# Direct stacks at a row step of seven, a banded load in four pieces, six gated-product tiles and a mix by head pairs in a fused embedding, attention and expert block

## The chip, the core and the metric

The kernel runs on one core of a Trainium2 chip (trn2). The metric is the device time of one launch in microseconds (us). The kernel before took 1214.71, 1216.16 and 1226.27 us in three runs, median 1216.16. The profile is of one further execution, which took 1225.52 us with a span of 1223.7 us.

## The reference, cut to what matters

There are eight samples. Each has 256 image tokens of 4 heads by 64 features and 128 text tokens, together 384 rows of 256.

```python
# token mix, per sample (n): 256 rows, 4 heads of 64
q, k, v = x @ Wq + bq, x @ Wk + bk, x @ Wv + bv           # per head
num = exp(w_bias * mask) @ (exp(k) * v);  den = exp(w_bias * mask) @ exp(k)
h   = layernorm((sigmoid(q) * num / den) @ out_w + out_b + x) * ln_g + ln_b
h   = concat([h, W_E[x_txt] * 16])                         # 384 rows of 256
# attention with relative keys and values in a window of +-4, 16 heads of 16
a   = layernorm(h);  q, k, v = a @ Wq + bq, a @ Wk + bk, a @ Wv + bv
w   = softmax(q @ k.T + band(q @ rel_k))
h   = h + (w @ v + band_of(w) @ rel_v) @ Wo + bo
# 8 experts of 256 hidden units, all computed, weighted by a router
x2  = layernorm(h);  r = router(sigmoid(x2 @ Wr))          # zone, top 2, normalise
out = h + sum_e r[e] * ((silu(x2 @ Wg[e]) * (x2 @ Wu[e])) @ Wd[e])
```

## The kernel before, in words

Every engine runs the same list of named steps, made by `schedule`, and each step does that engine's part of it (`rounds`). A pass works on two samples: the mix and attention of sample b and the experts of sample b-1. Sample 0 is a pass without experts (with the one-time setup and the splitting of the expert weights), then come seven passes with both (b = 1 to 7; a loop of six and one more), then the experts of sample 7 alone.

The steps of a pass, in order. **Mix**: `residual` (the output projection of the sample before, L925), `mix_in` (keys and values L716, queries L721: one matmul for each head and row tile, over 64 feature rows and a row of ones for the bias), `turn_x2`, `mix_sums` (L732, L739; DVE forms the quotient with a reciprocal of 512 columns, L1179), `router` (L941), `mix_out` (L751 output product, L754 the identity that adds x and the bias, head by head), `mix_norm`, `router_rank`, `norm_stats`, `router_pick`, `turn_norm` (the normalisation of DVE L1160 and the transposes of PE L696). **Projections**: `project_qk` (L780), `project_rel` (L789), `project_v` (L799). Queries and keys are held as sums of three bf16 parts. Six slots of parts are stacked on the 128 rows of `q_st` and `k_st`, so that one matmul forms all six products. Each part first goes to DRAM (`d_parts`, L598) and from there, by row, to its slot (L603, row step of eight). Relative logits go to DRAM as a band (L614) and come back whole (L630). **First pass** (`maxima`, 24 items of two tiles): PE forms scores and adds the band (L820, L828), DVE takes row maxima (L1266), ACT turns the band head pair by head pair (L1054). **Second pass** (`attend`, 24 items): scores again (L868), DVE adds the band (L1287), ACT takes exponentials (L1076), POOL copies out windows (L1539), PE multiplies by the values (L885). **Out**: `turn_outputs`, `turn_attn`, `turn_weights`, `rel_values`.

Between these steps PE gets expert work: for each of 8 experts two gate tiles and two up tiles (L954, six matmuls each, which can be cut in two halves) and three down tiles (L975). The gate goes through ACT (`silu`, L1115), the product of gate and up is a DVE step (`hidden`, L1408, into `hT`, a ring of three tiles), and the down result is added by DVE (`accumulate`, L1420). One PSUM bank each holds gate and up, and there is one `silu` tile: an up tile waits for the `hidden` of the tile before it, and `silu` waits for it too. The numbers in `FILL_MIX`, `FILL_NEGATE`, `FILL_OUT` and `PER_ITEM` say how many pieces follow each step. DVE's `hidden` steps stand in DVE's own in-order list wherever the schedule has put them.

In sample 0, POOL splits the gate and up weights into two parts (L1508, L1511) after SP's loads of them (L581), which SP issues behind the loads of `k_st`; POOL's windows (L1539) stand behind that in its list.

## Time and profile before

| what | value |
|---|---|
| runs | 1214.71, 1216.16, 1226.27 us |
| profiled execution | 1225.52 us, span 1223.7 us |
| PE busy / DVE / ACT / POOL | 84% / 61% / 37% / 20% of the span |
| granted TensorE clock, mean | 0.94 of 2.4 GHz |
| instructions | 16778 |
| DMA | 87.87 MB, 96963 packets |

The page gives one execution. Busy PE time includes pipelined overlap, so the order of instructions in the timeline tells more than the shares: a start time in it minus the start before it is what the work between them cost. In brackets stands how long an engine was idle before a row, and what it waited for.

### The profile page before, as it was taken

To read this page: it belongs to the slowest core of one execution; us is meant where nothing else is said; L and a number is where in the kernel's file an instruction comes from. 1 tells how busy PE (TensorE), PEld (TensorE's weight loads), DVE (VectorE), ACT (ScalarE), POOL (GpSimd) and SP (SyncE) were. 2 spreads that over 40 slices of the span, in tenths; PEclk is the share of its full clock that TensorE was granted. 3 is DMA by queue.
4 is the path that set the end of the run, shared out by engine and by line. 5 is a ranking of instruction groups with operands and counts; after the bars stand their busy time and mean duration, and the time that the engine had idled before them with its cause. 6 is when DMAs were issued, how large, how long until landed. Compare 5 with 4: busy or idle time off the path is not lost.

```text
span 1223.7 us, 16778 instructions
## 1 busy us (share of the span) xinstructions
PE 1033.1 (84%) x5668; PEld 747.0 (61%) x5668; DVE 749.9 (61%) x1605; ACT 450.2 (37%) x651; POOL 242.5 (20%) x262
## 2 busy tenths in 40 slices
PE   5446689879898899988998798988999888998798
PEld 4211278627785387735886277754877367862687
DVE  4456365874668556674658746685467846497343
ACT  1234412472234622454124722345224531337211
POOL 4248220041200402022200412013020313004000
PEclk9667899999999989989899999999899999999899
DMA  5395205402082102702054020812027020621100
GB/s 144 129 232 161 40 5 158 85 10 58 0 207 43 38 19 68 172 10 44 14 161 80 10 57 7 214 30 40 18 78 163 10 52 5 183 60 28 27 1 13
DMA packets 96963, 87.87 MB, mean 72 GB/s; under 512 B 67282, under 2 KB 85075, under 8 KB 95091
## 3 DMA queue, kind: packets, MB, share of 16 engines
q1 hardware_dynamic: 96524, 86.24, 28.6%
q0 software_dynamic: 384, 1.05, 0.3%
q8 instruction: 17, 0.28, 0.1%
q14 instruction: 38, 0.30, 0.1%
HBM read 60.35 MB, written 26.92 MB: 71 GB/s over the span
## 4 chain that ended last, share of the span: by engine, by line
PE 33%; issue 24%; DVE 19%; DMA 9%; SPq 5%; ACT 5%; POOL 4%; POOLq 0%; DVEq 0%; ACTq 0%
PE S L954 9%; DMA k_st<-d_parts 6%; PE S L975 5%; SPq L603 4%; DVE maxima L1266 4%; PE S L885 4%; PE S L868 4%; DVE S L1287 3%; PE S L780 3%; PE S L820 3%; ACT scratch L1076 3%; PE S L696 2%; DMA txt_row<-in_L_txt_W_E,txt_idx 1%; DVE res L1420 1%; DVE hT L1408 1%
## 5 line engine op out<-in xcount | busy, mean ns | idle before, releaser
L1539 POOL TENSOR_TENSOR bands<-scratch,one 64x432 f32<-64x432 f32 x128 | 119.2, 931 | 516.0 <-ACT scratch L1076 510.4
L1115 ACT ACTIVATE silu<-S 128x384 f32<-128x384 f32 x128 | 62.9, 491 | 373.8 <-PE S L954 306.6
L975 PE MATMUL S<-w_d,hT 128*128 128x256 f32 x768 | 185.7, 386 | 1.5 <-DVE hT L1408 0.7
L1266 DVE TENSOR_REDUCE maxima<-S 128x2 f32<-128x768 f32 x192 | 174.1, 949 | 18.2 <-PE S L828 16.5
L1287 DVE TENSOR_TENSOR S<-S,bands 64x144 f32<-64x144 f32 x384 | 154.4, 402 | 44.9 <-PE S L868 34.1
L1076 ACT ACTIVATE scratch<-S 128x768 f32<-128x768 f32 x192 | 155.4, 811 | 60.3 <-DVE S L1287 46.4
L975 PEld LDWEIGHTS S<-w_d,hT 128*128 128x128 f32 x768 | 144.0, 192 | 22.9 <-issue 2.3
L820 PE MATMUL S<-k_st,q_st 128*128 128x384 bf16 x384 | 107.6, 336 | 46.8 <-DMA k_st<-d_parts 28.7
L1408 DVE TENSOR_TENSOR hT<-silu,S 128x384 f32<-128x384 f32 x128 | 70.6, 552 | 103.5 <-PE S L954 96.9
L868 PE MATMUL S<-q_st,k_st 128*128 128x384 bf16 x384 | 98.4, 357 | 39.0 <-ACT scratch L1076 37.7
L868 PEld LDWEIGHTS S<-q_st,k_st 128*128 128x128 bf16 x384 | 25.7, 99 | 130.6 <-ACT scratch L1076 97.8
L1420 DVE SCALAR_TENSOR_TENSOR res<-S,wgt,res 128x256 f32<-128x256 f32 x168 | 74.1, 478 | 40.8 <-PE S L975 40.8
L820 PEld LDWEIGHTS S<-k_st,q_st 128*128 128x128 bf16 x384 | 37.6, 98 | 99.3 <-issue 38.7
L1054 ACT ACTIVATE scratch<-scratch 128x816 bf16<-128x816 bf16 x56 | 92.6, 1700 | 14.9 <-DMA scratch<-d_band_t 14.9
L885 PE MATMUL S<-scratch,v_one 128*17 128x384 f32 x768 | 84.5, 525 | 12.4 <-ACT scratch L1076 12.3
L954 PE MATMUL S<-x_hi,wu_hi 128*128 128x384 f32 x256 | 74.0, 371 | 19.0 <-DVE hT L1408 19.0
L828 PE MATMUL S<-scratch,ident_b 128*128 128x132 bf16 (+1 forms) x384 | 86.0, 225 | 0.0
L954 PE MATMUL S<-x_hi,wg_hi 128*128 128x384 f32 x256 | 78.2, 387 | 0.0
L954 PE MATMUL S<-x_lo,wg_hi 128*128 128x384 f32 x256 | 74.0, 353 | 0.0
L954 PE MATMUL S<-x_lo,wu_hi 128*128 128x384 f32 x256 | 72.1, 350 | 0.0
L954 PE MATMUL S<-x_hi,wu_lo 128*128 128x384 f32 x256 | 67.0, 343 | 0.0
L954 PE MATMUL S<-x_hi,wg_lo 128*128 128x384 f32 x256 | 66.3, 341 | 0.0
(167 smaller groups left out, 1482.0 us busy)
## 6 DMA issues: line engine op xcount, KB each, us to landing
bands<-d_band_s SPq DMA_DIRECT2D x16, 864.0 KB, 9.0
scratch<-d_band_t SPq DMA_DIRECT2D x8, 1632.0 KB, 8.5
d_parts<-scratch SPq DMA_DIRECT2D x48, 192.0 KB, 1.9
q_st<-d_parts SPq DMA_DIRECT2D x48, 192.0 KB
k_st<-d_parts SPq DMA_DIRECT2D x48, 192.0 KB
d_band_w<-bands SPq DMA_DIRECT2D x32, 240.0 KB, 3.8
out<-scratch SPq DMA_DIRECT2D x8, 384.0 KB, 2.6
x_in<-in_x SPq DMA_DIRECT2D x8, 256.0 KB, 3.5
```

The lines of the kernel that those rows point to most:

```text
L820: pe.matmul(S[:, bank, PAD:PAD + T], q_st[:, h, i * P:(i + 1) * P], k_st[:, h, :], start=True, stop=False, skip_group_check=True)
L828: mm = pe.matmul(S[rows, bank, at + w0:at + w1], ident_b[rows, rows], band_h[rows, i, h, w0:w1], start=False, stop=True, skip_group_check= ...
L868: mm = pe.matmul(S[:, 2 * (n % 3) + l, PAD:PAD + T], k_st[:, h, i * P:(i + 1) * P], q_st[:, h, :], start=True, stop=True)
L885: mm = pe.matmul(S[32 * l:32 * l + VC, 6 + g % 2, 0:T], v_one[:, i, h, :], p_t[:, h % PTS, i, :], start=(i == VALUE_TILES[0]), stop=(i == ...
L954: mm = pe.matmul(dst[:, 0:T], ws[:, e, k, m * P:(m + 1) * P], xs[:, k, :], start=(j == 0), stop=(j == 3 * KT - 1), skip_group_check=True)
L975: mm = pe.matmul(D[:, i // 2, (i % 2) * E:(i % 2 + 1) * E], hT[:, (FT * e + m) % 3, i * P:(i + 1) * P], w_d[:, e, m, :], start=(m == 0), s ...
L1054: nc.scalar.activation(band_h[:, :, heads], band_t[:, :, :, heads].rearrange("p i w h -> p i h w"), ACT.Copy).then_inc(band_turned.sem, 1)
L1076: nc.scalar.activation(dst, S[:, c0:c0 + 2, PAD:PAD + T], ACT.Exp).then_inc(exp_done.sem, 1)
L1266: dve.tensor_reduce(dst, S[:, c0:c0 + 2, PAD:PAD + T], AX, ALU.max).then_inc(max_done.sem, 1)
L1287: dve.tensor_tensor(win, win, band, ALU.add).then_inc(sc_add.sem, 1)
L1420: dve.scalar_tensor_tensor((out_st if last else res)[:, i], D[:, i // 2, (i % 2) * E:(i % 2 + 1) * E], wgt[:, i, e:e + 1], res[:, i], ALU. ...
L1539: nc.gpsimd.tensor_tensor(bands[rows, :, :, 2 * pair:2 * pair + 2].rearrange("p i w h -> p h i w"), win, one[rows].unsqueeze(2).unsqueeze( ...
```

## The change

Neutral list, by part. **Mix**: `x_in` now holds head h in rows 0 to 63 and head h+1 in rows 64 to 127, so keys, values and queries are made for two heads at once; the biases come from a bf16 matmul with ones; the identity product of `mix_out` is by head pair and, with the bias, stands ahead of the output product; DVE forms the quotient in two halves. **Stacks**: parts go straight from the scratch tile to the rows of `q_st` and `k_st`, with a row step of seven; `d_parts` is gone. **Band**: written to DRAM with narrower rows, loaded in four pieces of 32 rows, and spread by four copies each time into a cleared `band_h`; POOL clears it (`band_clear`). **Experts**: a ring of six gated-product tiles, and the fill as strings: `h` is a gate or up tile, `g` half of one, `p` a down tile. `router_rank` is cut in two (`rank_sum`), `norm_scale` (DVE's normalisation for `turn_norm`) stands ahead of `rank_sum` and `router_pick`. The code for down tiles in the second pass exists, but `FILL_ATTEND` is empty, as there was none before either. **Setup**: fewer loads on SP, eight small ones on ACT, the clearing of `bands` later.

```diff
+STEP = 7
+NEG_AT = AD * STEP
...
-WB = BT + 2 * WIN
-ROWB = WB * AH
+WB = P + 2 * WIN
+BR = 32
+WR = BR + 2 * WIN
+ROWR = WR * AH
+BAND_R = P * (TT * ROWR + AH)
...
-            ("project_rel", 1), ("project_v", 14)]
-PIECE = {"gate": 10, "up": 10, "down": 16}
-PER_ITEM = 9
+N_NEG_BQ = 2
...
+            ("mix_out", ""), ("router_zone", "h"), ("mix_norm", "h"), ("router_rank", "hh"),
+            ("norm_stats", "h"), ("norm_scale", ""), ("rank_sum", "hhh"), ("turn_norm", "h"), ("router_pick", ""),
+            ("project_qk", ""), ("project_rel", "h"), ("project_v", "hppphpppppp")]
+FILL_MAXIMA = "." + 6 * "g" + "ppp" + 14 * "g"
 WEIGHTS_MAXIMA, WEIGHTS_ATTEND = (10, 18), (2, 12)
 VALUE_TILES = (2, 0, 1)
-FILL_NEGATE = 3
-FILL_OUT = [("turn_outputs", 3), ("turn_attn", 5), ("turn_weights", 1), ("rel_values", 1)]
+FILL_NEGATE = "hppp"
+FILL_ATTEND = {}
...
+R_TILES = 6
...
+        hidden_tiles = [hT[:, n] for n in range(4)] + [zone(7168 + T * n, T) for n in range(R_TILES - 4)]
...
+        def spread_band(c, heads):
+            return band_h[c * BR:(c + 1) * BR, :, heads, c * BR:c * BR + WR]
...
-                sp.dma_start(x_in[0:F, :, :], a["x"][b]).then_inc(x_loaded.sem, 16)
+                flat = x_in[:].rearrange("c l h -> c (l h)")
+                sp.dma_start(flat[0:F], a["x"][b].rearrange("c l h -> c (l h)")).then_inc(x_loaded.sem, 16)
+                sp.dma_start(flat[F:P, 0:L * H - 1], a["x"][b].rearrange("c l h -> c (l h)")[:, 1:]
+                             ).then_inc(x_loaded.sem, 16)
...
-                def part_out(n, done, k, out):
+                def stack(st, base, order, part, done, k, into):
                     sp.wait_ge(done.sem, done.at(b, k))
-                    sp.dma_start(d_parts[n], parts[n]
-                                 ).then_inc(out.sem, 16)
-                def stack(st, base, order):
                     for n in range(SLOTS):
-                        sp.dma_start(
-                            st[NEG + n:P:G8].rearrange("p h t -> p (h t)"),
...
+                                st[n:NEG_AT:STEP].rearrange("p h t -> p (h t)"),
+                                parts[base + part].rearrange("p m t -> p (m t)")
+                            ).then_inc(into.sem, 16)
 
                 if later(b):
...
-                sp.dma_start(band_t.rearrange("p i w h -> p i (w h)"),
-                             dram(d_band_t, 0, (ROWB, P), (P * ROWB, TT), (1, ROWB))
-                             ).then_inc(band_t_in.sem, 16)
-                sp.wait_ge(k_out.sem, k_out.at(b, 3))
-                stack(k_st, 3, K_PART)
+                    sp.wait_ge(pool_consts, 7 + len(NEVER_WRITTEN))
...
+                sp.dma_start(dram(d_band_t, 0, (TT * ROWR + AH, P), (ROWR, TT), (1, RJ)), rel_log_b
+                             ).then_inc(rel_t_out.sem, 16)
+                stack(k_st, 3, K_PART, 0, proj_act, 6, k_stacked)
+                stack(k_st, 3, K_PART, 1, split, 5, k_stacked)
+                sp.wait_ge(split.sem, split.at(b, 6))
+                sp.wait_ge(rel_t_out.sem, rel_t_out.at(b, 1))
+                for c in range(P // BR):
+                    sp.dma_start(band_t[c * BR:(c + 1) * BR].rearrange("p i w h -> p (i w h)"),
+                                 dram(d_band_t, c * BR * (TT * ROWR + AH), (TT * ROWR, BR), (1, TT * ROWR))
+                                 ).then_inc(band_t_in.sem, 16)
+                stack(k_st, 3, K_PART, 2, split, 6, k_stacked)
...
-                        mm = pe.matmul(S[:, i, h * P:(h + 1) * P], x_in[:, i * P:(i + 1) * P, h],
-                                       wkv[:], start=True, stop=True)
+                    pe.matmul(S[:, i].rearrange("p (h c) -> p h c", h=H), ones_b[:],
+                              bias_b[:, 0:2 * F].unsqueeze(1).broadcast_to([P, H, 2 * F]),
+                              start=True, stop=False, skip_group_check=True)
+                    for m in range(H // 2):
+                        mm = pe.matmul(S[:, i, m * 2 * P:(m + 1) * 2 * P], x_in[:, i * P:(i + 1) * P, 2 * m],
+                                       wkv[:].rearrange("p h c -> p (h c)"),
+                                       start=False, stop=(m == H // 2 - 1), skip_group_check=True)
                     mm.then_inc(mix_pe.sem, 1)
...
-                pe.wait_ge(mix_dve.sem, mix_dve.at(b, 5))
+                pe.matmul(S[:, 1].rearrange("p (i e) -> p i e", i=IT), ones_b[:],
+                          bias_b[:, 2 * F:].unsqueeze(1).broadcast_to([P, IT, E]),
+                          start=True, stop=False, skip_group_check=True)
                 for i in range(IT):
-                    for k in range(KT):
-                        pe.matmul(S[:, 1, i * E:(i + 1) * E], y_t[:, k, i * P:(i + 1) * P], out_w[:, k, :],
-                                  start=(k == 0), stop=False, skip_group_check=True)
-                    for h in range(H):
-                        mm = pe.matmul(S[:, 1, i * E + h * F:i * E + (h + 1) * F],
-                                       x_in[:, i * P:(i + 1) * P, h], resid[:, h, :],
-                                       start=False, stop=(h == H - 1), skip_group_check=True)
-                    mm.then_inc(mix_pe.sem, 1)
+                    for m in range(H // 2):
+                        pe.matmul(S[:, 1, i * E + m * P:i * E + (m + 1) * P],
+                                  x_in[:, i * P:(i + 1) * P, 2 * m], ident[:],
+                                  start=False, stop=False, skip_group_check=True)
+                for k in range(KT):
...
-                    pe.wait_ge(band_first.sem, band_first.at(b, 2))
+                    pe.wait_ge(band_first.sem, band_first.at(b, P // BR))
...
-                    nc.scalar.activation(band_h[:, :, heads], band_t[:, :, :, heads].rearrange("p i w h -> p i h w"),
-                                         ACT.Copy).then_inc(band_turned.sem, 1)
+                    for c in range(P // BR):
+                        turned_band = nc.scalar.activation(spread_band(c, heads), loaded_band(c, heads), ACT.Copy)
+                    turned_band.then_inc(band_turned.sem, 1)
...
+                    k = 2 + 3 * m
+                    dve.wait_ge(mix_pe.sem, mix_pe.at(b, 4))
+                    dve.scalar_tensor_tensor(dd[:, m], eq[:, m], 1.0, O[:, m * L:(m + 1) * L], ALU.add, ALU.mult
+                                             ).then_inc(mix_dve.sem, 1)
+                    dve.wait_ge(mix_dve.sem, mix_dve.at(b, k + 1))
+                    dve.reciprocal(dd[:, m], dd[:, m]).then_inc(mix_dve.sem, 1)
+                    dve.wait_ge(mix_pe.sem, mix_pe.at(b, 5))
+                    dve.wait_ge(mix_dve.sem, mix_dve.at(b, k + 2))
+                    dve.tensor_tensor(y_t[:, m], S[:, 0, m * L:(m + 1) * L], dd[:, m], ALU.mult
+                                      ).then_inc(mix_dve.sem, 1)
...
+                    dve.wait_ge(band_t_in.sem, band_t_in.at(b, P // BR))
+                    dve.wait_ge(band_clear.sem, band_clear.at(b, 2))
+                    for c in range(P // BR // 2):
+                        dve.tensor_copy(spread_band(c, slice(0, 2)), loaded_band(c, slice(0, 2))
+                                        ).then_inc(band_first.sem, 1)
                 dve.wait_ge(max_pe.sem, max_pe.at(b, n + 1))
                 (h, i), (h2, _) = tiles_of(n)
...
+            def rank_sum(b):
+                step = stepper(b, [R_DIST + 8])
                 step(dve.tensor_tensor(rpair, rpair, rpair2, ALU.add))
                 step(dve.tensor_reduce(rank, rpair, AX, ALU.add))
...
+            def project_v(b):
+                parts_end = 3 * KT * T // 2
+                pool.wait_ge(q_stacked.sem, q_stacked.at(b, SLOTS + 1))
+                nc.gpsimd.tensor_tensor(spare[:, 4:5], one[:], one[:], ALU.mult)
+                nc.gpsimd.memset(Z[:, 0:parts_end], 0.0).then_inc(band_clear.sem, 1)
+                pool.wait_ge(split.sem, split.at(b, 6))
+                pool.wait_ge(rel_t_out.sem, rel_t_out.at(b, 1))
+                nc.gpsimd.tensor_tensor(spare[:, 5:6], one[:], one[:], ALU.mult)
+                nc.gpsimd.memset(Z[:, parts_end:BAND_H], 0.0).then_inc(band_clear.sem, 1)
```

How the change moves instructions, at three places of a pass.

PE, from the gate tile behind `router` to the up tile behind `mix_out`. Before:

```order
L954 MATMUL S<-x_hi,wg_hi 128x384 x2
L954 MATMUL S<-x_lo,wg_hi 128x384 x2
L954 MATMUL S<-x_hi,wg_lo 128x384 x2
L748 REGISTER_ALU
L751 MATMUL S<-out_w,scratch 128x256 x2
L754 MATMUL S<-resid,x_in 128x64 x4
L751 MATMUL S<-out_w,scratch 128x256 x2
L754 MATMUL S<-resid,x_in 128x64 x4
L954 MATMUL S<-x_hi,wu_hi 128x384 x2
L954 MATMUL S<-x_lo,wu_hi 128x384 x2
L954 MATMUL S<-x_hi,wu_lo 128x384 x2
```

Now:

```order
L983 MATMUL S<-x_hi,wg_hi 128x384 x2
L983 MATMUL S<-x_lo,wg_hi 128x384 x2
L983 MATMUL S<-x_hi,wg_lo 128x384 x2
L777 MATMUL S<-bias_b,ones_b 128x512
L782 MATMUL S<-ident,x_in 128x128 x4
L786 REGISTER_ALU
L788 MATMUL S<-out_w,scratch 128x256 x2
L786 REGISTER_ALU
L788 MATMUL S<-out_w,scratch 128x256 x2
L983 MATMUL S<-x_hi,wu_hi 128x384 x2
L983 MATMUL S<-x_lo,wu_hi 128x384 x2
L983 MATMUL S<-x_hi,wu_lo 128x384 x2
```

The four matmuls that add x (L754 before, L782 now, two heads each) and the bias matmul (L777) stand ahead of the output product, and half of the matmuls of 64 columns are gone.

DVE, from the second `hidden` to what follows the statistics of `norm_stats` (`hT<-silu,S` is `hidden`, `hid,mv,rstd` the normalisation for `turn_norm`, which before came after `router_pick`). Before:

```order
L1408 TENSOR_TENSOR hT<-silu,S 128x384
L1227 ISA
L1149 BN_STATS stat<-hid 128x6 x3
L1150 ISA
L1152 MEMSET spare 128x1
L1154 BN_AGGR mv<-stat 128x2 x3
L1403 REGISTER_ALU
L1408 TENSOR_TENSOR hT<-silu,S 128x384
```

Now:

```order
L1208 ISA
L1210 MEMSET spare 128x1
L1212 BN_AGGR mv<-stat 128x2 x3
L1218 TENSOR_SCALAR scratch<-hid,mv,rstd 128x256 x3
L1444 TENSOR_TENSOR scratch<-scratch 128x192
L1400 REGISTER_ALU
L1445 TENSOR_REDUCE scratch<-scratch 128x24
L1400 REGISTER_ALU
L1467 REGISTER_ALU
L1471 TENSOR_TENSOR hT<-silu,S 128x384
L1467 REGISTER_ALU
L1471 TENSOR_TENSOR hT<-silu,S 128x384
```

Now the normalisation and the end of the ranking stand ahead of the third `hidden`, and the fourth follows it directly.

SP, from the write of the band to the last load of `k_st` (`scratch` holds the parts, and `d_band_t` the band in DRAM). Before:

```order
L614 DMA d_band_t<-scratch 128x3x144
L597 REGISTER_ALU
L598 DMA d_parts<-scratch 128x768
L597 REGISTER_ALU
L598 DMA d_parts<-scratch 128x768
L621 ISA
L624 DMA q_st<-d_zero 2x6144
L625 ISA
L603 DMA q_st<-d_parts 16x6144 x6
L629 ISA
L630 DMA scratch<-d_band_t 128x3x2176
L603 DMA k_st<-d_parts 16x6144 x6
```

Now:

```order
L630 REGISTER_ALU
L633 DMA q_st<-scratch 16x8x768
L647 REGISTER_ALU
L648 DMA d_band_t<-scratch 128x3x144
L630 REGISTER_ALU
L633 DMA k_st<-scratch 16x8x768 x3
L630 REGISTER_ALU
L633 DMA k_st<-scratch 16x8x768 x2
L653 REGISTER_ALU
L654 ISA
L656 DMA scratch<-d_band_t 32x1920 x4
L633 DMA k_st<-scratch 16x8x768
```

The writes of parts to DRAM (L598; two of the six are in the rows above) are gone, the loads of a part follow as soon as that part exists, and only one load of `k_st` stands behind the four band loads.

## Rows read from the trace of the kernel before

**Rows 1.** Chain of the end: start, duration, what; starts of the projections in three passes.

```profile
758.74 5.17 PE S L780 x16
...
901.97 5.17 PE S L780 x16
...
1041.97 2.59 PE S L780 x8
```

**Rows 2.** Timeline of PE in one pass: start, duration, instruction, [idle before].

```profile
721.67 2.86 PE L925 MATMUL S<-w_o,scratch 128*128 128x256 f32 x12 [1.03 <-DVE scratch L1420]
724.36 3.79 PE L716 MATMUL S<-wkv,x_in 128*128 128x128 f32 x16
728.08 2.01 PE L721 MATMUL S<-x_in,wq_t 128*64 128x256 f32 x8
...
737.55 1.13 PE L751 MATMUL S<-out_w,scratch 128*128 128x256 f32 x4
...
742.82 0.60 PE L954 MATMUL S<-x_hi,wu_hi 128*128 128x384 f32 x2
...
746.73 0.61 PE L954 MATMUL S<-x_hi,wu_hi 128*128 128x384 f32 x2 [1.55 <-DVE hT L1408]
...
750.57 0.63 PE L954 MATMUL S<-x_hi,wu_hi 128*128 128x384 f32 x2 [1.48 <-DVE hT L1408]
...
755.76 0.88 PE L696 MATMUL S<-ident,scratch 128*128 128x128 f32 x6 [1.27 <-DVE scratch L1160]
...
786.54 0.33 PE L820 MATMUL S<-k_st,q_st 128*128 128x384 bf16 x1 [1.13 <-DMA k_st<-d_parts]
```

**Rows 3.** Timeline of DVE in the same pass.

```profile
728.61 0.42 DVE L1167 TENSOR_TENSOR scratch<-scratch,S 128x256 f32<-128x256 f32 x1 [1.45 <-ACT scratch L1002]
...
745.21 1.00 DVE L1160 TENSOR_SCALAR hid<-S,mv,rstd 128x256 f32<-128x256 f32 x2 [0.63 <-POOL rstd L1449]
...
748.61 0.78 DVE L1380 TENSOR_TENSOR scratch<-scratch 128x192 f32<-128x192 f32 x1
749.42 0.35 DVE L1381 TENSOR_REDUCE scratch<-scratch 128x24 f32<-128x192 f32 x1
...
750.43 1.07 DVE L1149 BATCH_NORM_STATS2 stat<-hid 128x6 f32<-128x256 f32 x3
...
754.64 1.06 DVE L1160 TENSOR_SCALAR scratch<-hid,mv,rstd 128x256 f32<-128x256 f32 x3
```

**Rows 4.** Chain of the end: two gate and two up tiles, three down tiles.

```profile
1173.67 4.22 PE S L954 x24
1177.89 2.59 PE S L975 x12
```

**Rows 5.** Groups by line: busy us, mean ns of one, idle before.

```profile
L1266 DVE TENSOR_REDUCE maxima<-S 128x2 f32<-128x768 f32 x192 | 174.1, 949 | 18.2 <-PE S L828 16.5
...
L1054 ACT ACTIVATE scratch<-scratch 128x816 bf16<-128x816 bf16 x56 | 92.6, 1700 | 14.9 <-DMA scratch<-d_band_t 14.9
...
L1106 ACT ACTIVATE scratch<-scratch 128x24 f32<-128x24 f32 x8 | 1.8, 223 | 13.0 <-DVE scratch L1353 13.0
```

**Rows 6.** Windows: busy by engine, granted clock, DMA share, GB/s.

```profile
602.00:606.00 4.00, 4.00 (x15) 4.00 (x15) 2.41 (x11) 0.00 (x0) 1.29 (x3) 0.50 0.00 0
...
642.00:644.00 2.00, 2.00 (x13) 1.92 (x12) 0.45 (x2) 1.51 (x2) 0.00 (x0) 1.00 1.10 227
```

**Rows 7.** Timeline of PE in sample 0.

```profile
11.18 4.08 PE L716 MATMUL S<-wkv,x_in 128*128 128x128 f32 x16 [0.88 <-ACT ew_t L996]
...
28.76 1.93 PE L754 MATMUL S<-resid,x_in 128*128 128x64 f32 x8
...
75.70 0.48 PE L820 MATMUL S<-k_st,q_st 128*128 128x384 bf16 x1 [18.96 <-DMA k_st<-d_parts]
```

**Rows 8.** Timeline of POOL in sample 0.

```profile
78.46 3.60 POOL L1508 TENSOR_TENSOR wg_hi<-w_d,one 128x2048 fp32r<-128x2048 f32 x1 [36.08 <-DMA w_d<-in_L_ffn_Wg]
...
114.84 1.91 POOL L1539 TENSOR_TENSOR bands<-scratch,one 64x432 f32<-64x432 f32 x2
```

417 lines of the change are left out of this document (216 added, 201 removed).

## The prediction

> **What bounds the kernel now.** I read the page first: PE is busy most of the span, no other engine comes near it, and the granted clock is below full in some slices. Then the chain of what ended last, for the length of a pass: from the projections of one pass to those of the next it is 143.2 us, then 140.0 us [rows 1]. The two differ by a stretch at half clock, 1.2 GHz of 2.4, which the window 602 to 606 us shows as a granted clock of 0.50 [rows 6]; three of the seven passes of this execution have such a stretch. Then the timeline of PE in a pass at full clock [rows 2]. PE works nearly without a gap, so a pass is as long as its PE work, plus a few waits, except in the two attention passes. In the first of them DVE's row maxima take 24 x 0.949 us [rows 5], and expert work that fits between items costs nothing. In the second ACT and DVE set the pace, with no expert work before or now. From L925 at 721.67 to the first item at 786.54 it is 64.9 us; the waits in it are 1.55, 1.48, 1.27 and 1.13 us, and only the last is for `k_st` [rows 2]. So the direct stacks alone can give only about 1 us to a pass. Sample 0 has no expert work to hide anything: there PE waited 18.96 us for `k_st` [rows 7], and POOL waited 36.08 us for the first expert weights, which SP loads behind it [rows 8].
>
> **Prices.** A gate or up tile is 4.22 / 4 = 1.055 us, a down tile 2.59 / 3 = 0.86 us [rows 4].
>
> **The mix.** Keys and values took 3.72 us (724.36 to 728.08) for 16 instructions, queries 2.0 us for 8 [rows 2]. Half of them go, and two bias matmuls of 512 columns come; I price those at 0.22 us each, the price of one L975 instruction (2.59 / 12), between nothing and twice that. So 5.7 becomes 1.9 + 0.4 + 1.0 = 3.3 us, 2.4 less. But the next step, `turn_x2`, waits for DVE's normalisation of the residual, which also needs the output projection's statistics. DVE waited 1.45 us for the second half of the mix just ahead of it [rows 3]; that much and the 0.4 us of the step can go, at most, and then POOL's root sets it. I take 1.15 us of the 2.4, between 0 and 1.85. `mix_out` took 5.27 us (737.55 to 742.82): eight output instructions at 0.216 and sixteen of 64 columns at about 0.22. Eight of the latter and one bias matmul now come ahead, while DVE forms the quotient; they end about when its second half is ready, so the wait of about 0.36 us ahead of `mix_out` goes too, and 3.7 us stand for 5.27. `mix_out` ended 21.15 us after L925; now it is 21.15 - 1.15 - 1.6 - 0.35 = 18.05 us.
>
> **From there to `turn_norm`.** Before, 12.94 us (742.82 to 755.76), with `norm_scale` behind the whole ranking and the picking. Now the DVE list says: statistics, root, `mix_norm`, `hidden`, three ranking operations, `hidden`, statistics, root, `norm_scale`, `rank_sum`, and only then the next two `hidden`. Statistics of `hid` started 7.6 us behind `mix_out` (750.43 - 742.82), and the 1.2 us of `rank_sum` (748.61 to 749.42, and 0.35) stood ahead of them [rows 3]; now 6.4. Statistics and root of two tiles took 2.4 us (742.82 to 745.21), so 2.7 for three, and `norm_scale` 1.06, so its end is at 10.15, better than 12.94. But `rank_sum` ends at 11.3 and the third `hidden` at 11.8. The fourth up tile waits for that: there is one PSUM bank for up. PE has one tile to do in between and then waits about 3.3 us, where it had down tiles before. The fourth up and fifth gate tile then end at 13.95. `turn_norm` is thus at 14.0 behind `mix_out` instead of 12.94, although its input is ready at 10.2. At 18.05 + 14.0 it stands at 32.0 us, before at 34.1.
>
> **To the first pass.** Before, 755.76 to 786.54 is 30.8 us: 12 tiles (12.7), 8 down tiles (6.9), 1.1 us of waiting, and 10.1 us of transposes and projections. Now 10.1 + 4 x 1.055 + 9 x 0.86 = 22.1, and about 1.5 us more: the first item needs the spread band, and DVE's two spreading copies stand behind eight accumulations, the last of which can start only at the end of the down tiles. So the first pass starts at 55.7 us after L925 instead of 64.9: 9.2 us less. 7.0 us of it is work that was moved (5 tiles and 2 down tiles), not saved.
>
> **The stacks.** In a pass, q and k are 12 x 192 KB, band 0.48 MB (1.63 before), and `d_parts` 1.15 MB are gone. The trace has no copy from SBUF to SBUF with this shape. While the old stacks ran, the DMA engines moved 227 GB/s at a share of 1.10 [rows 6], so 2.8 MB are 12.5 us. They start as soon as the first part exists, some 6 us behind `turn_norm`, and end near 51 us, before the first item wants them at 55.7; hidden, with 4 to 5 us of slack. *From the Trainium skill*, "SBUF — State Buffer", section on the DMA port swizzle: a port belongs to a group of four partitions, the next eight groups lie on eight ports, and each port carries about 27 GB/s. By it rows at a step of eight reach 8 of 16 ports, 218 GB/s, which the row's 227 agrees with roughly, and a step of seven spreads over more. That would only add slack in a pass, and 2 to 3 us to the gain in sample 0.
>
> **The band.** ACT spread a head pair in 1.70 us for 816 elements; now it is four copies of 240. An instruction with 24 elements took 0.223 us [rows 5], so the fixed part is between 0 and 0.22, and a copy costs 0.50 to 0.66 us. I take 0.64, so 2.6 us for a group. A group has three items, some 3.1 us with the `hidden` and `accumulate` steps, and ACT has 0.4 us of `silu` in it: just hidden. *The Trainium skill*, "VectorE: DVE Perf Modes", section on the TRN2 errata, states a fixed 224 cycles for a ScalarE instruction from SBUF, which speaks against cutting it in four; by it, as an estimate, a copy would be 0.63 us, and the group stays hidden as well. POOL's clearing (3264 columns) lies beside the loads.
>
> **First pass, out.** The first pass takes 20 half tiles and 3 down tiles now, 14 and 4 before: 2.3 us more work between DVE's 24 items. PE's item is about 0.45 us and a half tile 0.53, so 0.98 against DVE's 0.95 and a share of `hidden`: balanced. I take 0.3 us. Behind the second pass stand 8 tiles and 9 down tiles, before 6 and 6: 4.7 us more. There `p` follows an up tile directly, and waits 0.8 us for its `hidden`. So out costs 5.5 us more.
>
> **Sum of a pass:** -9.2 + 0.3 + 5.5 = -3.4 us, times 7 = -24. Bounds for a pass: -6.5 (if PE loses little to the waits for `hidden`) to 0.
>
> **Sample 0.** The mix starts 1.7 us earlier (the loads for the mask come first), and it is shorter by the PE terms above, by the quotient's overlap and by the clearing of `bands` that no longer stands ahead, so the projections come 9 to 10 us earlier; L754 ended near 30.7 [rows 7]. The k stack no longer goes over DRAM: PE waited 18.96 us for it [rows 7], and now I expect a wait of 8 us. So the first weights reach POOL at 58 instead of 78.5, and POOL's 36.4 us from there to its first window (78.46 to 114.84) [rows 8] follow unchanged. All of that is on the path: PE has the second pass to do behind it. -20 us, between -9.5 (stacks as slow as before) and -23.
>
> **Tail.** The same expert work; waits are dealt differently; 0, at most 2 us either way.
>
> Sum: 1225.5 - 24 - 20 = 1181.5 us for an execution like the profiled one, which is 9.4 us over the median, about its three stretches at half clock. Against the median of 1216.2 it gives 1172; I forecast **1173 us**.
>
> **Rivals.** *Half clock in every pass.* The new 3.3 us wait lies where stretches at half clock began before; 3.2 us a pass [rows 1], seven times: 1195. For it: PE idles more there. Against: mix and router are denser. Chance 0.15. *A pass gains nothing.* The moved work stays PE work, and the cadence of the first pass is PE's: only sample 0 gains, 1196. Chance 0.13. *The waits for `hidden` are not there*, since DVE is ahead of my count: 3.5 us less in a pass, 1148. Chance 0.15. *The stacks are slower*, the one on the other side: 1536-byte pieces into 16 rows. They have 17.7 us before the first item waits, that is 160 GB/s; each microsecond over that costs 8. The gain of 43 us is gone at 23 us, 120 GB/s; at 100 GB/s the wait is 10 us a sample and sample 0 loses more: 1255. Against: the writes of parts to DRAM had the same pieces. Chance 0.06. *Part of it does not do what it says:* "no expert work in the second pass" changes nothing. The rest, 0.51, is my forecast.
>
> **Numbers.** Range 1145 to 1202: it takes in all but the slow stacks and the ends of the bounds. A measurement can tell about 1%, 12 us. Faster by over 1%: 0.90, the same 0.06, slower 0.04.
>
> **What would show it.** No wait for `k_st` at the first item; a wait of about 3 us at an up tile between `mix_out` and `turn_norm`; the first pass about 56 us behind L925; the out part 5 us longer; copies of 0.6 us on ACT; POOL's first weights near 58 us. Wrong would be: a first item that waits for a stack, ACT's copies at over 0.87 us, or a pass still at 140 us.

## The result and the profile after

The changed kernel takes 1198.1 us (median of four runs, 1196.2 to 1199.1), the kernel before 1216.0: ratio 0.984, 95% interval [0.980, 0.988]. It is faster by 18 us, where 43 were forecast. The profiled execution took 1199.06 us with a span of 1197.0 us.

One pass of each at full clock, by the starts in the timeline of PE (start, duration, instruction, [idle before]). In the changed kernel the projections are L814, the first pass L853, the second L897, the output projection L954 (L925 before) and the gate and up tiles L983. Before:

```profile
901.81 2.74 PE L780 MATMUL S<-scratch,w_q 128*128 128x384 f32 x8
...
930.15 0.33 PE L820 MATMUL S<-k_st,q_st 128*128 128x384 bf16 x1 [1.50 <-DMA k_st<-d_parts]
...
961.15 1.24 PE L868 MATMUL S<-q_st,k_st 128*128 128x384 bf16 x6
...
1004.82 2.83 PE L925 MATMUL S<-w_o,scratch 128*128 128x256 f32 x12 [1.12 <-DVE scratch L1420]
```

After:

```profile
177.67 2.74 PE L814 MATMUL S<-scratch,w_q 128*128 128x384 f32 x8
...
199.26 0.34 PE L853 MATMUL S<-k_st,q_st 128*128 128x384 bf16 x1 [0.90 <-DVE scratch L1321]
...
231.92 1.24 PE L897 MATMUL S<-q_st,k_st 128*128 128x384 bf16 x6
...
281.25 2.86 PE L954 MATMUL S<-w_o,scratch 128*128 128x256 f32 x12 [1.03 <-DVE scratch L1483]
...
314.89 2.74 PE L814 MATMUL S<-scratch,w_q 128*128 128x384 f32 x8
```

| stretch at full clock | before | after | difference | forecast |
|---|---|---|---|---|
| output projection to projections | 37.0 | 33.6 | -3.4 | |
| projections to first item | 28.3 | 21.6 | -6.7 | -9.2 for these two |
| first pass | 31.0 | 32.7 | +1.7 | +0.3 |
| second pass and out | 43.7 | 49.3 | +5.6 | +5.5 |
| sum | 140.0 | 137.2 | -2.8 | -3.4 |

But only the first interval after is like that. The projections start at 177.67, 314.89, 454.82, 594.78, 734.77, 874.73 and 1014.62 us: 137.2 once, then five times 139.9 to 140.0. A pass in its steady form is as long as one at full clock before, which the prediction had named as a sign of being wrong. Where it went, in the timeline of PE in the fifth pass, counted by output projections (compare [rows 2]):

```profile
714.31 1.91 PE L782 MATMUL S<-ident,x_in 128*128 128x128 f32 x8
716.05 1.89 PE L788 MATMUL S<-out_w,scratch 128*128 128x256 f32 x8
717.59 0.70 PE L983 MATMUL S<-x_hi,wu_hi 128*128 128x384 f32 x2
...
721.65 0.62 PE L983 MATMUL S<-x_hi,wu_hi 128*128 128x384 f32 x2 [1.59 <-DVE hT L1471]
...
729.36 1.01 PE L983 MATMUL S<-x_hi,wu_hi 128*128 128x384 f32 x2 [2.67 <-DVE hT L1471]
730.16 0.84 PE L983 MATMUL S<-x_lo,wu_hi 128*128 128x384 f32 x2
...
733.06 0.82 PE L721 MATMUL S<-ident,scratch 128*128 128x128 f32 x6
```

DVE ahead of that wait (compare [rows 3]):

```profile
724.17 1.07 DVE L1207 BATCH_NORM_STATS2 stat<-hid 128x6 f32<-128x256 f32 x3
...
726.84 1.06 DVE L1218 TENSOR_SCALAR scratch<-hid,mv,rstd 128x256 f32<-128x256 f32 x3 [1.25 <-POOL rstd L1514]
...
728.20 0.35 DVE L1445 TENSOR_REDUCE scratch<-scratch 128x24 f32<-128x192 f32 x1
728.75 0.56 DVE L1471 TENSOR_TENSOR hT<-silu,S 128x384 f32<-128x384 f32 x1 [0.19 <-DVE scratch L1445]
```

The windows during and behind the wait, in the fifth pass and in the second (granted clock third from the end; compare [rows 6]):

```profile
726.50:729.30 2.80, 0.18 (x2) 0.00 (x0) 2.23 (x6) 0.00 (x0) 1.63 (x2) 0.99 0.00 0
729.30:732.30 3.00, 2.94 (x9) 2.94 (x10) 0.55 (x3) 0.49 (x1) 0.54 (x1) 0.50 0.00 0
...
309.00:312.00 3.00, 1.03 (x6) 1.03 (x7) 1.69 (x5) 0.49 (x1) 1.86 (x1) 1.00 0.00 0
312.00:315.00 3.00, 3.00 (x21) 2.97 (x20) 2.26 (x12) 1.26 (x3) 0.00 (x0) 1.00 0.00 0
```

`mix_out` ended 717.59 - 699.60 = 17.99 us behind the output projection (forecast 18.05), the wait is 2.67 us (3.3). The two tiles behind it run at half clock, 3.7 us for 2.2, so that projections come 35.1 us behind L954 and not 33.6. A second half-clock stretch, 5 us into the second pass, costs 1.2 us: the second pass and the out part take 50.5 us in these passes and 49.3 in the one shown. The window where it begins, and the same place in the pass that was spared:

```profile
374.30:375.80 1.50, 1.46 (x4) 0.18 (x4) 1.41 (x4) 1.44 (x2) 1.02 (x2) 0.50 0.00 0
...
237.00:238.50 1.50, 1.14 (x8) 0.29 (x12) 1.41 (x4) 1.44 (x2) 1.03 (x2) 1.00 0.00 0
```

Before, three passes had two such stretches as well. One lay in the second pass and cost 2.1 us (45.7 to 45.8 us to the output projection, for 43.6 to 43.7). The other cost 1.6 us and lay elsewhere, from `mix_out` on, with PE busy all the time:

```profile
452.00:456.00 4.00, 3.90 (x15) 3.23 (x15) 1.48 (x7) 2.11 (x4) 0.00 (x0) 0.58 0.00 0
456.00:460.00 4.00, 4.00 (x15) 3.64 (x15) 0.39 (x2) 0.00 (x0) 0.00 (x0) 0.50 0.00 0
```

Sample 0 after, on PE and then on POOL (compare [rows 7, 8]):

```profile
14.15 0.59 PE L741 MATMUL S<-bias_b,ones_b 128*128 128x512 bf16 x1 [5.04 <-DMA x_in<-in_x]
...
44.60 5.46 PE L814 MATMUL S<-scratch,w_q 128*128 128x384 f32 x8 [2.71 <-DVE ident_b L1284]
...
65.62 0.48 PE L853 MATMUL S<-k_st,q_st 128*128 128x384 bf16 x1 [8.89 <-ACT scratch L1095]
```

```profile
25.91 0.60 POOL L1533 TENSOR_TENSOR hid<-txt_row,root_e 128x256 f32<-128x256 f32 x1 [9.35 <-DMA txt_row<-in_L_txt_W_E,txt_idx]
26.46 2.65 POOL L1539 MEMSET k_st<- 128x3072 f32 x1
29.05 2.65 POOL L1539 MEMSET q_st<- 128x3072 f32 x1
31.78 0.19 POOL L1511 TENSOR_TENSOR rstd<-mv,eps 128x2 f32<-128x2 f32 x1
...
70.76 3.60 POOL L1584 TENSOR_TENSOR wg_hi<-w_d,one 128x2048 fp32r<-128x2048 f32 x1 [9.69 <-DMA w_d<-in_L_ffn_Wg]
```

The first output projection is at 142.7 us (before 150.1): 7.4 us gained, 20 forecast. From the last one to the end it is 77.7 us (before 79.0).

### The profile page after: what moved, and what is told of

Same layout as the page of the kernel before. It is cut to its first block, busy times and chain, and to the rows that moved or that the text cites. A ratio compares the mean times of both kernels' runs of the same rounds, so it can differ in the third digit from the quotient of the medians.

```text
span 1197.0 us, 16806 instructions
## 1 busy us (share of the span) xinstructions
PE 1005.6 (84%) x5532; PEld 717.1 (60%) x5532; DVE 745.1 (62%) x1632; ACT 516.5 (43%) x836; POOL 262.2 (22%) x293
## 4 chain that ended last, share of the span: by engine, by line
PE 43%; issue 24%; DVE 15%; ACT 6%; POOL 6%; DMA 5%; SPq 1%; DVEq 0%; POOLq 0%; ACTq 0%
PE S L983 13%; PE S L1005 10%; PE S L914 4%; DVE S L1348 4%; PE S L814 3%; PE S L897 3%; PE S L853 3%; ACT scratch L1123 3%; DVE maxima L1327 3%; DMA txt_row<-in_L_txt_W_E,txt_idx 2%; PE S L833 2%; ACT scratch L1101 2%; DVE res L1483 1%; DVE hT L1471 1%; PE S L721 1%
## 5 line engine op out<-in xcount | busy, mean ns | idle before, releaser
L1005 PE MATMUL S<-w_d,hT 128*128 128x256 f32 x576 | 138.6, 384 | 10.3 <-DVE hT L1471 9.2
L1101 ACT ACTIVATE scratch<-scratch 32x240 bf16<-32x240 bf16 x224 | 144.5, 645 | 3.3
L897 PE MATMUL S<-q_st,k_st 128*128 128x384 bf16 x384 | 98.1, 356 | 41.3 <-ACT scratch L1123 37.7
L853 PE MATMUL S<-k_st,q_st 128*128 128x384 bf16 x384 | 107.3, 334 | 27.2 <-DVE maxima L1327 11.6
L1005 PEld LDWEIGHTS S<-w_d,hT 128*128 128x128 f32 x576 | 106.0, 190 | 31.2 <-issue 15.0
L983 PE MATMUL S<-x_hi,wu_hi 128*128 128x384 f32 x256 | 77.8, 386 | 33.8 <-DVE hT L1471 33.7
L897 PEld LDWEIGHTS S<-q_st,k_st 128*128 128x128 bf16 x384 | 25.9, 99 | 132.0 <-ACT scratch L1123 100.5
L1471 DVE TENSOR_TENSOR hT<-silu,S 128x384 f32<-128x384 f32 x96 | 52.9, 551 | 81.9 <-PE S L983 72.7
L914 PE MATMUL S<-scratch,v_one 128*17 128x384 f32 x768 | 84.1, 522 | 12.4 <-ACT scratch L1123 12.3
L853 PEld LDWEIGHTS S<-k_st,q_st 128*128 128x128 bf16 x384 | 37.5, 98 | 75.8 <-DVE maxima L1327 27.5
L983 PE MATMUL S<-x_hi,wg_hi 128*128 128x384 f32 x256 | 77.4, 384 | 0.0
L983 PE MATMUL S<-x_lo,wg_hi 128*128 128x384 f32 x256 | 76.4, 358 | 0.0
L983 PE MATMUL S<-x_lo,wu_hi 128*128 128x384 f32 x256 | 76.3, 358 | 0.0
L983 PEld LDWEIGHTS S<-x_hi,wu_hi 128*128 128x128 f32 x256 | 43.3, 196 | 44.0 <-DVE hT L1471 40.8
L1511 POOL TENSOR_TENSOR rstd<-mv,eps 128x3 f32<-128x3 f32 (+1 forms) x24 | 4.6, 193 | 295.0 <-DVE mv L1212 294.9
```

Source lines behind the costliest of these rows:

```text
L853: pe.matmul(S[:, bank, PAD:PAD + T], q_st[:, h, i * P:(i + 1) * P], k_st[:, h, :], start=True, stop=False, skip_group_check=True)
L897: mm = pe.matmul(S[:, 2 * (n % 3) + l, PAD:PAD + T], k_st[:, h, i * P:(i + 1) * P], q_st[:, h, :], start=True, stop=True)
L914: mm = pe.matmul(S[32 * l:32 * l + VC, 6, 0:T], v_one[:, i, h, :], p_t[:, h % PTS, i, :], start=(i == VALUE_TILES[0]), stop=(i == VALUE_TI ...
L983: mm = pe.matmul(dst[:, 0:T], ws[:, e, k, m * P:(m + 1) * P], xs[:, k, :], start=(j == 0), stop=(j == 3 * KT - 1), skip_group_check=True)
L1005: mm = pe.matmul(down_at(i, spare), hidden_tiles[(FT * e + m) % R_TILES][:, i * P:(i + 1) * P], w_d[:, e, m, :], start=(m == 0), stop=(m = ...
L1101: turned_band = nc.scalar.activation(spread_band(c, heads), loaded_band(c, heads), ACT.Copy)
```

## The experiments

All are edits of the changed kernel (1198.1 us). The kernel before, run beside each set, took 1216 to 1219 us, so times of different sets that differ by 3 us or less do not tell by themselves; there the rows decide.

**The wait and the clock.** One tile moved in the list:

```diff
-            ("norm_stats", "h"), ("norm_scale", ""), ("rank_sum", "hhh"), ("turn_norm", "h"), ("router_pick", ""),
+            ("norm_stats", "hh"), ("norm_scale", ""), ("rank_sum", "hh"), ("turn_norm", "h"), ("router_pick", ""),
```

> The changed kernel with one up tile moved in the list from behind rank_sum to behind norm_stats, so that on DVE the third hidden stands ahead of norm_scale and rank_sum. In the changed kernel PE waits 2.67 us at the up tile ahead of turn_norm, and from the third pass on the two tiles behind that wait run at half clock and take 1.5 us more. Theory A (the place of the hidden makes the wait, and the wait brings the half clock at this place): the wait goes, turn_norm follows within 1 us of norm_scale, the granted clock stays at 1.00 there, a pass takes 135.5 to 136.5 us instead of 139.9, and the kernel 1169 to 1176 us. Rival B (the half clock comes whether PE waits there or not): 1.5 us a pass stay, 1180 us. Rival C (the stacks or the band become the wait in place of it): PE waits for k_st or for the spread band at the first item, 1190 us or more.

Measured 1173.8 us, ratio to before 0.964 [0.961, 0.967]: 24 us for a tile. On PE the up tile follows without a gap, and `turn_norm` is 28.9 us behind the output projection of 685.9, where it was 33.5:

```profile
712.37 0.51 PE L983 MATMUL S<-x_hi,wg_lo 128*128 128x384 f32 x2
712.71 0.52 PE L983 MATMUL S<-x_hi,wu_hi 128*128 128x384 f32 x2
...
714.83 0.81 PE L721 MATMUL S<-ident,scratch 128*128 128x128 f32 x6
```

The granted clock is 1.00 from 711 to 717 us, and a pass takes 134.8 to 135.9 us. Theory A holds. It does not tell the idle time from the clock. For that the wait was left, and filled:

```diff
+                again = [3, 4, 5] + list(range(6)) + [0, 1, 2] if dst is G and n == 3 and half else []
-                for j in range(3 * half, 3 * half + 3):
+                for j in again + list(range(3 * half, 3 * half + 3)):
```

> The changed kernel with the 2.7 us wait at the fourth up tile filled: PE computes the gate tile ahead of it two times more (the result is the same, 2.1 us of matmuls), and then waits 0.6 us. Nothing else is moved. The experts of the last sample at the end do it too, up to 2 us. Theory A (an idle PE is what the half clock behind this wait follows): the granted clock is 1.00 in the two tiles behind the wait in every pass, projections 33.6 us behind the output projection in place of 35.1, 1189 to 1194 us. Rival B (it does not hang on this wait): 35.1 us as now, 1198 to 1201 us.

1191.1 us. Same order, 2.1 us more work in each pass and at the end, and 7 us less: projections 33.6 to 33.9 us behind L954 in every pass but the first, as in the one pass of the changed kernel at full clock. The up tile behind the filled wait in the fifth pass, and the window from it on:

```profile
726.19 0.62 PE L984 MATMUL S<-x_hi,wu_hi 128*128 128x384 f32 x2 [0.55 <-DVE hT L1472]
```

```profile
726.10:729.10 3.00, 2.91 (x19) 2.88 (x20) 1.37 (x7) 0.99 (x3) 0.59 (x1) 1.00 0.00 0
```

So in this order it is the idle PE that the half clock follows, and theory A holds. Nothing was moved in the second pass, and yet its stretch went too in most passes: second pass and out take 49.2 to 49.3 us in five of seven passes, where the changed kernel has 49.3 in one. So filling the wait gave back most of both stretches, 10.5 us over the six intervals; 1.6 us in the first pass and 2.1 us at the end went to the repeated tiles. The profiled execution of the first experiment is 27.2 us shorter than that of the changed kernel. By the same rows about 7 us of it are the clock behind the wait (1.5 us in five passes), 2 us are half clock in the second pass, and the rest, some 18, the wait.

With `norm_scale` behind `router_pick` again, the tiles left as the change deals them:

```diff
-            ("norm_stats", "h"), ("norm_scale", ""), ("rank_sum", "hhh"), ("turn_norm", "h"), ("router_pick", ""),
+            ("norm_stats", "h"), ("rank_sum", "hhh"), ("router_pick", ""), ("norm_scale", ""), ("turn_norm", "h"),
```

> The changed kernel with norm_scale behind rank_sum and router_pick again, as in the kernel before, everything else left. Theory A (with the tiles as the change deals them, the early norm_scale has no worth: the 2.3 us that it and the wait for its root put ahead of the third hidden are given back as a wait at the up tile): the wait at the up tile falls from 2.7 us to about 0.4, PE waits for norm_scale at turn_norm about 3 us instead, turn_norm within 1 us of where it is now, 1192 to 1204 us. Rival B (the early norm_scale brings turn_norm forward by 2 us or more a pass, as its place promised): 1212 us or more.

1205.7 us, 1.7 us above the range of A and 6 below that of B. The wait at the up tile falls to 0.34 us and PE waits 2.77 us at `turn_norm` instead, as A had it. Projections come 35.4 to 35.7 us behind L954 in most passes, the first item 57.5, for 35.1 and 56.7. The early normalisation is worth about 1 us a pass, as long as it stands ahead of a `hidden` that PE waits for.

**The stacks.** The parts by way of DRAM again, in the old order (`part_out` for each part, then the loads, at a step of seven):

```diff
+                    sp.dma_start(d_parts[n], parts[n]).then_inc(parts_out[n // 3].sem, 16)
...
-                                parts[base + part].rearrange("p m t -> p (m t)")
+                                d_parts[base + part].rearrange("(d g) m t -> d (g m t)", d=AD)
```

> The changed kernel with the old way of the parts, everything else left: each part is written to DRAM and loaded from there to its rows of q_st and k_st, at the step of seven, in the order of the kernel before. Theory A (the forecast's reading: in a pass the stacks are hidden either way up to their slack, in sample 0 they are on the path): sample 0's first item comes 5 to 9 us later than 65.6, a pass has 4 us of slack and the way over DRAM costs about 4 to 6 us more, so 0 to 2 us of wait for k_st at the first item of a pass; 1205 to 1218 us. Rival B (hidden in a pass altogether): 1204 to 1208 us with no wait for k_st after sample 0. Rival C (the way over DRAM is over its slack by far): 3 us or more in each pass, over 1225 us.

1243.6 us, rival C. The wait is for the band. Its loads stand in SP's list behind six writes more, and are issued 17.4 us behind the start of the projections, where it was 12.3. PE and then the waits from 620 to 645 us:

```profile
642.44 0.50 PE L865 MATMUL S<-k_st,q_st 128*128 128x384 bf16 x1 [4.70 <-ACT scratch L1107]
```

```profile
ACT scratch L1107 <- DMA scratch<-d_band_t: 8.4, 1, 8.4
```

In the kernel before, PE waited 1.13 us for the old way in a pass [rows 2]. With seven us of work moved behind the first item, it waits 4.3 to 5.3 us there, where the changed kernel waits 0.9 us for DVE's copies of the band. Whether the six writes slow the band or only push its loads back in the list, this run does not tell.

The step alone, eight for seven (the maxima in rows 6 and 7):

```diff
-STEP = 7
-NEG_AT = AD * STEP
+STEP = 8
+NEG_AT = 6
```

> The changed kernel with the parts at a row step of eight in q_st and k_st (as in the kernel before), everything else left, the two rows of the maxima in rows 6 and 7. In the changed kernel the stacks moved some 270 to 290 GB/s and the last part was issued 4 us before the first item. Theory A (the step decides how many ways into SBUF a copy has, but the stacks are hidden in a pass with 4 us to spare): the DMA rate while the stacks run falls to about 200 GB/s, each pass is longer by 0 to 1.5 us, sample 0 by 2 to 4 us, 1200 to 1210 us. Rival B (the step makes no difference): rate as before, 1198 us. Rival C (the stacks have no slack): 3 us or more in each pass, over 1220 us.

1199.6 us, 0.4 us under the range of theory A. What A says happens: the rate falls, which rules out B, and in a pass it is hidden. While the stacks run, the DMA engines move 273 GB/s at step seven and 236 at step eight (first row the changed kernel, second this one), and a part of k lands 3.0 us after its issue or 4.9:

```profile
744.00:747.00 3.00, 3.00 (x17) 2.77 (x16) 2.27 (x6) 0.49 (x1) 1.64 (x4) 1.00 0.95 273
```

```profile
750.00:753.00 3.00, 3.00 (x17) 2.77 (x16) 2.15 (x6) 0.49 (x1) 0.37 (x2) 1.00 1.15 236
```

In sample 0 the first item waits 10.9 us for 8.9. By the Trainium skill, "SBUF — State Buffer", section on the DMA port swizzle, rows at a step of eight reach eight of 16 ports, as an estimate some 218 GB/s at its 27 each. The trace agrees in direction only: step eight is the slower, but its 236 lies above that figure. The half clock shifted as well, at no cost in sum: in four passes the projections come 36.4 us behind L954 for 35.1, and the second pass and out take 49.3 for 50.5.

**The mix.** Keys, values and identity product by single heads, over 64 rows:

```diff
-                        mm = pe.matmul(S[:, i, m * 2 * P:(m + 1) * 2 * P], x_in[:, i * P:(i + 1) * P, 2 * m],
-                                       wkv[:].rearrange("p h c -> p (h c)"),
+                        mm = pe.matmul(S[:, i, m * P:(m + 1) * P], x_in[0:F, i * P:(i + 1) * P, m],
+                                       wkv[0:F, 0],
```

> The changed kernel with the mix's keys and values and the identity product by single heads again (sixteen matmuls each, over 64 rows), the bias matmuls and all else left. Theory A (the mix is PE work on the path): 16 x 0.217 us more less what the waits around it take up, 3.0 to 3.6 us a pass at full clock, eight samples, 1221 to 1227 us. Rival B (DVE's quotient and the roots set the end of the mix): half of it or less, under 1211 us.

1251.7 us, more than either theory had. Windows of the identity product (L782) and of the output product behind it:

```profile
753.00:755.00 2.00, 2.00 (x9) 1.88 (x9) 0.00 (x0) 1.13 (x2) 0.00 (x0) 0.50 0.00 0
755.00:758.00 3.00, 3.00 (x9) 2.37 (x9) 0.00 (x0) 0.00 (x0) 0.00 (x0) 0.50 0.00 0
```

Half clock with PE busy all the time. Projections come 41.1 and 44.0 us behind L954 in turn. The same counts and columns over 128 rows, against the run over 64:

```diff
-                        mm = pe.matmul(S[:, i, m * P:(m + 1) * P], x_in[0:F, i * P:(i + 1) * P, m],
-                                       wkv[0:F, 0],
+                        mm = pe.matmul(S[:, i, m * P:(m + 1) * P], x_in[:, i * P:(i + 1) * P, m // 2 * 2],
+                                       wkv[:, m % 2],
...
-                                  x_in[0:F, i * P:(i + 1) * P, m], ident[0:F, 0:F],
+                                  x_in[:, i * P:(i + 1) * P, m // 2 * 2], ident[:, m % 2 * F:(m % 2 + 1) * F],
```

> The mix by single heads once more (sixteen matmuls each for keys and values and for the identity product, as in the run before with 53 us more than the changed kernel), but over all 128 rows of x_in, with zeros in the weights of the other head, as the kernel before did it; columns, counts and order are those of the run over 64 rows. That run lost 7.5 us a pass: 2.5 and 2.2 us for the matmuls at full clock, the rest in stretches at half clock that began in these matmuls while PE had no idle time. Theory A (matmuls over few rows bring the half clock): 4.5 us a pass are lost, 1228 to 1235 us. Rival B (matmuls of few columns bring it, however many rows they have): as over 64 rows, 1245 us or more. Rival C (the loss in the matmuls was one of rows too): under 1225 us.

1225.8 us, between A and C, 27.7 us above the changed kernel. The profiled executions differ by 25.6 us in span: 3.4 us of matmuls in each of seven passes (projections at 37.0 us behind L954 where the clock is full, 33.6 + 3.4), and 1.8 in sample 0. The clock stays at half no longer than in the changed kernel, but one of the two stretches lies elsewhere: in five passes it begins in `mix_out`, with PE busy all the time, and then the wait of 2.68 us is passed at full clock. The two places in the third pass:

```profile
449.00:452.00 3.00, 3.00 (x11) 2.49 (x10) 0.41 (x2) 0.00 (x0) 0.00 (x0) 0.64 0.00 0
...
462.90:465.90 3.00, 2.94 (x19) 2.91 (x20) 1.36 (x7) 1.01 (x3) 0.54 (x1) 1.00 0.00 0
```

The two runs by single heads differ by the rows alone, and over 64 rows there is more half clock: 26 us in the whole kernel. And the mix by head pairs is worth 3.4 us a pass, some 25 us in all, more than the whole gain of the change.

**Sample 0.** The loads of x and the indices first:

```diff
+                    sp.dma_start(txt_idx[:], a["txt_t"][b]).then_inc(idx_loaded.sem, 16)
+                    load_x(b, False)
+                    bias_rows()
                     load(0)
-                    bias_rows()
-                    load_x(b)
```

> The changed kernel with the one-time loads of SP in another order: the text indices and the two loads of x first, then the bias rows, then w_bias, mask and ident. In the changed kernel x landed 14 us after the start, the text gather of POOL ended at 25.9 us and POOL's two memsets behind it made the root of the mix 1.9 us late; the projections of sample 0 came at 44.6 us, no sooner than in the kernel before, where 35 us had been expected. Theory A (the order of the loads cost the expected gain at the start of sample 0): the mix starts at 11 to 13 us, POOL's memsets are done before 20 us, projections at 40 to 41.5 us, POOL's first expert weights 3 to 4 us earlier than 70.8, kernel 1194 to 1195 us. Rival B (the bandwidth of the setup loads, not their order, is what x waits for): projections at 43 us or later, 1197 us or more.

1201.8 us, projections of sample 0 at 49.2 us, the mix from 21.1 us on. Both numbers are those of rival B, but the cause is not the one it names: PE no longer waits for x. Mask and `ident` now landed at 12.6 us, and then DVE's cast met POOL's memsets of `k_st` and `q_st` (12.12 to 17.37 us). It had taken 0.43 us:

```profile
12.57 5.08 DVE L1186 CAST scratch<-scratch 128x512 f32<-128x512 uint8 x1 [7.46 <-DMA ident<-in_ident]
```

The memsets alone moved ahead of the gather, in POOL's `mix_in`:

```diff
             def mix_in(b):
+                if not later(b):
...
+                        nc.gpsimd.memset(st[:].rearrange("p h t -> p (h t)").bitcast(F32), value
+                                         ).then_inc(pool_consts, 1)
                 pool.wait_ge(idx_loaded.sem, idx_loaded.at(b, 1))
```

> The changed kernel with only POOL's two memsets of q_st and k_st put ahead of the text gather of sample 0. Theory A (1.9 us of the late projections of sample 0 are these memsets, which stood between the gather that landed at 25.9 us and the root of the mix): projections at 42.7 to 43.5 us instead of 44.6, the kernel 1 to 2 us faster, 1196 to 1197 us. Rival B (the memsets at the start hold DVE's first copies up, and what they gain is lost): 44 us or more, 1198 us.

1195.5 us, projections at 42.8 us, POOL's root at 29.99 us for 31.78, the first output projection at 139.8 us for 142.7: theory A, for sample 0. That the kernel is 2.6 us faster does not show it. In the profiled execution the next projections come at 177.71 us, as in the changed kernel (177.67), since a stretch at half clock takes the 2.9 us back (38.0 us behind L954 for 35.0), and what it gains later are stretches that are missing in other passes. To that, x ahead of the bias rows:

```diff
                     load(0)
-                    bias_rows()
                     load_x(b)
+                    bias_rows()
```

> The same, and x and the text indices loaded ahead of the bias rows, behind w_bias, mask and ident. Theory A (x is late because the three loads of bias rows stand ahead of it): x lands by 12 us, the mix of sample 0 starts by 13.5 us instead of 14.2. Rival B (what stands ahead of the mix moves with it: the bias rows, and DVE's six steps on them, are then last): start at 14 us or later, no gain over the run before it.

1198.7 us. The mix starts at 16.07 us for 14.13, since the bias rows landed at 13.5: rival B. In the three orders tried, whatever came last in the setup loads held the start.

The first expert weights loaded behind the setup, half of them split by POOL while it waited for the stacks:

```diff
                                         ALU.add).then_inc(hid_bo.sem, 1)
+                if not later(b):
+                    split_half(0)
...
-                    for n in range(2):
-                        load_experts(n, "L0_ffn_Wg", gu_loaded[n])
+                    sp.wait_ge(gu_low, 1)
+                    load_experts(0, "L0_ffn_Wu", gu_loaded[2])
```

> The changed kernel with the first expert weights loaded behind the setup loads of SP instead of behind the stacks of sample 0, their first half split by POOL ahead of its clearing of the band, and the third half loaded behind the stacks. Theory A (in sample 0 POOL's 36 us of splitting, which began at 70.8 us in the changed kernel and not at 58 as forecast, is on the path to the second pass): POOL's last split ends 9 to 13 us before 107, the projections of the first pass with experts come 4 to 7 us earlier, 1191 to 1194 us. Rival B (the second pass of sample 0 is as long without it): under 1.5 us, 1197 us. Rival C (POOL's split slows DVE down where it reads and writes SBUF, or the loads delay the setup): no gain or a loss.

1199.6 us, rival C. POOL's two instructions (42.08 to 50.41 us) held DVE up twice, in its products for `rel_k` and in its copies of the projection weights, and projections came at 52.2 us for 44.6:

```profile
40.58 5.18 DVE L1267 TENSOR_TENSOR rel_k<-scratch 128x72 f32<-128x72 f32 x2
...
45.69 4.96 DVE L1273 COPY w_q<-scratch 128x256 f32<-128x256 f32 x2
```

They had taken 1.77 and 0.65 us. The next output projection came at 143.9 us, only 1.2 later than in the changed kernel: the split that was early gave back most of the 7.6 us. So POOL's splitting is on the path of sample 0.

**Towards a faster version.** Three down tiles into the second pass:

```diff
-FILL_NEGATE = "hppp"
-FILL_ATTEND = {}
+FILL_NEGATE = "h"
+FILL_ATTEND = {5: "p", 10: "p", 15: "p"}
```

> The changed kernel with the three down tiles that stood ahead of the second pass put into it, behind items 5, 10 and 15 (PE, and their accumulations on DVE). Theory A (PE has 4 us of idle time in the second pass, DVE and ACT set its pace): 2.6 us of PE work leave the path and 1.4 us of DVE work enter it, a pass is 1 to 2 us shorter, 1184 to 1191 us. Rival B (the second pass is bound by the chain scores, DVE, ACT, values, with no slack for PE either): no change or up to 1 us a pass longer, 1198 to 1205 us.

1195.9 us: from a pass's first to its second pass 30.1 us for 32.7, and behind it 52.5 for 50.5. 0.5 us a pass is left in steady passes. The time lies between the two ranges, and neither theory is borne out in size.

A second `hidden` moved, on top of the first experiment:

```diff
-            ("mix_out", ""), ("router_zone", "h"), ("mix_norm", "h"), ("router_rank", "hh"),
-            ("norm_stats", "hh"), ("norm_scale", ""), ("rank_sum", "hh"), ("turn_norm", "h"), ("router_pick", ""),
-            ("project_qk", ""), ("project_rel", "h"), ("project_v", "hppphpppppp")]
+            ("mix_out", ""), ("router_zone", "hh"), ("mix_norm", ""), ("router_rank", "hh"),
+            ("norm_stats", "hh"), ("norm_scale", ""), ("rank_sum", "hhh"), ("turn_norm", "h"), ("router_pick", ""),
+            ("project_qk", ""), ("project_rel", "h"), ("project_v", "ppphpppppp")]
```

> The kernel with the third hidden ahead of norm_scale (1173.8 us) with one step more of the same kind: the first hidden ahead of the normalisation in mix_norm, where DVE waits 0.6 us for POOL's root, and one more tile ahead of turn_norm, one fewer behind project_v. Theory A (each wait of PE for a hidden is worth what it shows as long as DVE has a gap for it): 1.6 us a pass less, 1161 to 1164 us. Rival B (turn_norm then waits for DVE's norm_scale instead, or the stacks lose their slack): 1170 us or more.

1176.1 us, no better than 1173.8. The waits for `hidden`, 1.60 and 0.27 us, are now 0.28, 1.50 and 0.56 us: no gain, as rival B has it, but by another way. PE does not wait at `turn_norm` or for a stack; the wait moved to the next up tile. With that, the down tiles and the memsets (their edits above) together:

> The kernel with both hidden steps moved, three down tiles in the second pass (2.2 us less in the changed kernel), and in sample 0 POOL's two memsets of q_st and k_st ahead of the text gather instead of behind it, where they made the root of the mix 1.9 us late. If the gains add: that of the run with both hidden steps, less 2 to 4 us, 1158 to 1162 us; the projections of sample 0 at 42.7 us instead of 44.6. Rival (the down tiles in the second pass give nothing where PE has less to wait for; DVE is held up at the start by POOL's memsets): no better than the run with both hidden steps.

1167.6 us, between the range for gains that add and the rival. And with only the third `hidden` moved, the down tiles and the early memsets:

> As the run with all together (1167.6 us), but with only the third hidden moved, not the first one too. If the first hidden's move was worth nothing (1176.1 against 1173.8 us), this is 1165 to 1169 us; if it has worth next to the down tiles in the second pass, 1170 us or more.

1165.9 us (1163.6 to 1167.2), ratio to before 0.955 [0.947, 0.962]: within the range for a first `hidden` whose move is worth nothing. It is the lowest median here, 32 us below the changed kernel, though its runs overlap those of the version before it (1165.7 to 1168.4).

## Why the forecast was wrong in size

- **A pass at full clock** was forecast well: -2.8 us for -3.4. `mix_out` at 17.99 (18.05), first item at 55.2 behind the output projection (55.7), second pass and out +5.6 (+5.5), the stacks 4 us early. ACT's copies take 0.645 us (0.64; the fixed latency in the Trainium skill, "VectorE: DVE Perf Modes", section on the TRN2 errata, had given an estimate of 0.63, and the trace agrees). One size in it was off and does not show, which is luck: the queries take 1.97 us (704.59 to 706.56) where 1.0 was forecast, and the wait for the normalisation, still 0.30 us, takes that up. The term that was mis-sized is the first pass: +1.7 us for +0.3. An item with a half tile takes PE 1.03 us and not 0.98, which is 1 us in twenty of them; DVE takes 4.0 to 4.1 us for four maxima and a `hidden`, so the two stay about equal, at a slower pace than forecast. Over seven passes the whole is 4 us.
- **"Half clock" was put down as a rival** (0.15, 1195 us) where it was part of the likeliest case. The forecast saw the new wait and its size, and saw that stretches come and go, but it argued that a denser mix speaks against them. With the denser mix the one at `mix_out` no longer began there; instead the wait brought one of 1.5 us behind itself, and the one in the second pass stayed, at 1.2 us: 2.7 us in five of six intervals, 13.6 us. The filled wait shows the first. The cause of the second is open: it went in most passes of the filled run and shifted in that at step eight, though neither touched the second pass. The rival "a pass gains nothing" has the same number, 1196, but not the cause: at full clock a pass is 2.8 us shorter.
- **"From there to turn_norm"** took the wait for given. The step that was missing is to ask what the third `hidden` really needs: its up tile ended at 725.5 us, and DVE idled 1.25 us for POOL's root just behind. The wait itself had nearly the forecast size, 2.67 us for 3.3. By moving one tile the forecast of 1173 us is reached, which is chance and no merit.
- **Sample 0** is the largest miss, 12.6 us: projections at 44.6 us where 35 had been forecast, the first weights at 70.8 for 58. The step "the mix starts 1.7 us earlier" failed: x was issued at 4.0 us behind six loads, where before it was first, and the mix started 3 us later than before and 4.7 later than forecast. That the order of the loads is the cause is not shown, as the two other orders started it later still. "Shorter by the PE terms, the overlap and the clearing" gave 4.9 us, with the early memsets, not 8. Then POOL: the text indices also stand late, so its two memsets slid from 10 to 26 us and made the root 1.9 us late. That queue was not looked at. The stack and the weights took 3 us longer than forecast. Of this the memsets are shown by an experiment (2.9 us of sample 0), the rest is read from the trace.
- **The tail** gave 1.3 us, for 0.
- Together 12.6 + 13.6 + 4 - 1.3 = 29 us, against 25 to explain. The forecast had taken 9.4 us off for stretches of the profiled execution, and its intervals were 12.2 us over 140.0 in all; the rest is within what median and profiled execution differ.
- **The stacks' worth** was read as about 1 us a pass, from the wait in the kernel before. That says little about the change: by way of DRAM, the changed order costs 45 us. The mix by single heads costs 28. Both are over the 18 us that the change gained in all, because the rest of it (work moved out of their cover, a wait in front of `turn_norm`) costs.

## What to carry to other kernels

When a change moves fillers about, list for each tile that the busiest engine waits for what the other engine does ahead of it, and whether it must; moving one tile past an instruction that waits itself was worth more than the change. Price a new wait by the clock behind it too. And what a part is worth in the old order is not what it is worth in the new: its slack has been spent.

## What the runs showed of the hardware

- A wait of PE of 2.7 us was followed by 1.2 GHz for the next 3 us in five of the seven passes, and 2.1 us of matmuls in it kept the clock at 2.4. In the run by single heads over 128 rows, the same wait was passed at 2.4 GHz in the five passes that had been at 1.2 just before, in `mix_out`.
- Half clock comes with PE busy as well: in `mix_out` of the kernel before and of that run, and more of it in matmuls over 64 rows than in the same over 128 (1251.7 and 1225.8 us).
- POOL's large instructions held DVE's SBUF copies up until they ended, also over two in a row: 0.43 us became 5.08, 0.65 became 4.96. The Trainium skill, "SBUF — State Buffer", section "Who interferes with whom", states that a DVE instruction in a two-port mode and a GpSimd instruction exclude each other, and the later one blocks fully for the length of the other; both rows agree.
